# Two-layer graph network: second head's scores, a residual, a weight remainder and the degrees placed elsewhere in the start-up

### What is the reference?

```python
h = relu(layernorm(x))
deg = sum(adj, -1)
x = x + relu(concat(h, (adj @ h) / max(deg, 1e-6)) @ W.T)      # first layer
h = relu(layernorm(x))
q, k, v = h @ Wq.T + bq, h @ Wk.T + bk, h @ Wv.T + bv          # 8 heads of 32
attn = softmax((q @ k.T) * 32**-0.5 * (adj + adj))             # per head, 256 x 256
x = x + concat_heads(attn @ v) @ Wo.T + bo
```

### Which lines change?

- TensorE: in fill(), head 1's scores of batch 0 follow head 0's at once, and batch 2's neighbour product stands ahead of the transposition of batch 1's second norm. The first iteration leaves head 1's scores out.
- VectorE: the remainder of the output weights, which stood in iteration 1, and head 1's masked scores of batch 0 are taken in fill(). The degrees of batch 3 are no longer reduced here.
- ScalarE: sums batch 3's degrees, with the accumulating copy that serves batches 0 to 2. All four write the copy itself to the output buffer in place of a buffer of probabilities.
- GpSimd: head 1's negated maximum of batch 0 and the biased residual of batch 1 are computed in fill(), and no longer in iterations 0 and 1.

```diff
--- before.py
+++ after.py
@@ -603,14 +603,15 @@
                 neighbour_input(number(2))
                 self_product(number(2))
                 scores(number(0), 0)
+                scores(number(0), 1)
                 first_means(number(3))
                 values(number(0))
+                neighbours(number(2))
                 second_norm_transposed(number(1))
-                neighbours(number(2))
 
             def iteration(i):
                 for g in range(0, H, 2):
-                    if head_there(i, g + 1):
+                    if head_there(i, g + 1) and not (g == 0 and at_start(i, 0)):
                         scores(i, g + 1)
                     for head in (g - 4, g - 3):
                         if head_there(i, head):
@@ -762,7 +763,7 @@
                 wait_dma(act, s_adjq, m)
                 wait_count(act, s_deg_max, m, 1, 0)
                 for t in range(T):
-                    end = nc.scalar.activation(probs[HELD - 1][:, t, :], adjq_sb[m[1] % 2][:, t, :], copy,
+                    end = nc.scalar.activation(out_sb[1][:, t, :], adjq_sb[m[1] % 2][:, t, :], copy,
                                                 accum_out=deg[:, t:t + 1])
                 end.then_inc(s_deg, 1)
 
@@ -825,6 +826,8 @@
                         attn_copy(i, g - 4)
                     if g == 3 and there(i, 3):
                         neighbour_input_hi(shifted(i, 3))
+                    if g == 3 and at_start(i, 0):
+                        degrees(number(3))
                     if g == 5 and there(i, 2):
                         second_norm_hi(shifted(i, 2))
                     if g == 7 and there(i, 4):
@@ -1026,8 +1029,10 @@
                 weight_remainders(WV, WO, 5)
                 keys_lo(number(0))
                 second_statistics(number(1))
+                weight_remainders(WO, WO + T, 5)
                 masked_scores(number(0), 0)
                 neighbour_input_lo(number(2))
+                masked_scores(number(0), 1)
                 second_norm(number(1))
                 centre(number(3))
                 degree_inverses(number(2))
@@ -1052,7 +1057,7 @@
                         second_statistics(shifted(i, 2))
                     if g == 1 and head_there(i, 1):
                         inverse_sums(i, 1)
-                    if g == 2 and there(i, 3):
+                    if g == 2 and there(i, 3) and not at_start(i, 0):
                         degrees(shifted(i, 3))
                     if g == 2 and there(i, 1):
                         keys_lo(shifted(i, 1))
@@ -1103,8 +1108,6 @@
                          .then_inc(s_added, 1)
                     if g == 7 and there(i, 4):
                         first_norm_lo(shifted(i, 4))
-                    if g == 0 and at_start(i, 1):
-                        weight_remainders(WO, WO + T, 5)
             fill()
             run(dve, iteration)
 
@@ -1205,13 +1208,15 @@
                 adjacency_split(number(2))
                 second_factor(number(1))
                 negative_maxima(number(0), 0)
+                negative_maxima(number(0), 1)
                 residual_biased(number(0))
+                residual_biased(number(1))
                 first_factor(number(3))
                 adjacency_scaled(number(3))
 
             def iteration(i):
                 for g in range(H):
-                    if g == 0 and there(i) and not at_start(i, 0):
+                    if g == 0 and there(i) and not at_start(i, 0) and not at_start(i, 1):
                         residual_biased(i)
                     if g == 2 and at_start(i, 0):
                         adjacency_split(number(3))
```

### What did one profiled run look like?

The page is one execution under the profiler, slowest core; times in us unless marked ns, Lnnn a source line. Parts: engine busy times, 40 slices in busy tenths (PEclk is TensorE's granted clock), DMA queues, the critical chain, the costliest instruction groups (busy, mean ns, idle before and its releaser), DMA issues.

```text
span 617.3 us, 21517 instructions
## 1 busy us (share of the span) xinstructions
PE 601.9 (98%) x5526; PEld 560.8 (91%) x5526; DVE 546.9 (89%) x2118; ACT 545.8 (88%) x1652; POOL 501.3 (81%) x1065
## 2 busy tenths in 40 slices
PE   8997999999999999999999999999999999999987
PEld 8886999999999999999999999999999999999765
DVE  4788899999999999999999999999999999998763
ACT  4458899999999999999999999999999999998995
POOL 4568788898888889888888988888898888886773
PEclk9999899999999999999999999999999999999999
DMA  8366575666676667667666766766676676645551
GB/s 290 110 165 170 138 184 169 170 183 168 173 187 172 172 166 187 164 169 194 166 170 168 193 164 166 186 171 170 168 199 155 169 187 169 171 119 139 138 121 36
DMA packets 55751, 102.70 MB, mean 166 GB/s; under 512 B 9761, under 2 KB 10018, under 8 KB 55714
## 3 DMA queue, kind: packets, MB, share of 16 engines
q1 hardware_dynamic: 55714, 102.28, 63.3%
HBM read 35.13 MB, written 8.39 MB: 71 GB/s over the span
## 4 chain that ended last, share of the span: by engine, by line
PE 88%; ACT 3%; DVE 2%; issue 2%; POOL 2%; POOLq 0%; DVEq 0%; ACTq 0%
PE ps_front L372 48%; PE ps_t L381 17%; PE ps_s L415 9%; PE ps_ctx L436 9%; ACT probs L675 2%; PE ps_front L381 2%; POOL probs L1137 1%; PE ps_front L580 1%; DVE masked L874 1%; PE ps_s L399 0%; DVE y L861 0%; ACT attn_t_first L690 0%; PE ps_s L372 0%; PE ps_ctx L372 0%; DVE ctxt_lo L1087 0%
## 5 line engine op out<-in xcount | busy, mean ns | idle before, releaser
L1137 POOL TENSOR_SCALAR probs<-probs,inv_sum 128x256 f32<-128x256 f32 x512 | 254.0, 509 | 28.5 <-DVE inv_sum L884 28.2
L675 ACT ACTIVATE probs<-masked,neg_max 128x256 f32<-128x256 f32 x512 | 258.2, 516 | 8.2 <-POOL neg_max L1128 7.3
L874 DVE CUSTOM_DVE_ANT_0 masked<-ps_s,mask 128x256 f32<-128x256 f32 x512 | 194.4, 418 | 14.5 <-PE ps_s L415 7.2
L381 PE MATMUL ps_t<-ident,probs 128*128 128x128 f32 x1024 | 135.1, 274 | 3.7 <-POOL probs L1137 3.2
L381 PEld LDWEIGHTS ps_t<-ident,probs 128*128 128x128 f32 x1024 | 115.8, 141 | 5.5 <-POOL probs L1137 4.5
L415 PE MATMUL ps_s<-kq_stack 96*128 96x256 f32 x504 | 113.2, 306 | 1.8 <-DVE row_max L874 1.8
L675 ACT ACTIVATION_READ_ACCUMULATOR probs<-masked,neg_max 128x1 f32 x512 | 105.8, 207 | 0.0
L690 ACT ACTIVATE attn_t_first<-ps_t 128x512 f32<-128x512 f32 x128 | 75.7, 591 | 25.7 <-PE ps_t L381 25.6
L1128 POOL TENSOR_SCALAR neg_max<-row_max 128x2 f32<-128x2 f32 x256 | 58.5, 229 | 43.1 <-DVE row_max L874 26.2
L415 PEld LDWEIGHTS ps_s<-kq_stack 96*128 96x128 f32 x504 | 77.6, 192 | 3.8 <-DVE row_max L874 2.4
L690 ACT ACTIVATE attn_t_last<-ps_t 128x512 f32<-128x512 f32 x128 | 78.4, 613 | 0.3 <-PE ps_t L381 0.2
(11 more groups left out here) (127 smaller groups left out, 1635.9 us busy)
## 6 DMA issues: line engine op xcount, KB each, us to landing
kq_stack<-kq SPq DMA_DIRECT2D x384, 128.0 KB, 2.4
xt_sb<-xt SPq DMA_DIRECT2D x32, 256.0 KB, 4.1
x_sb<-x SPq DMA_DIRECT2D x32, 256.0 KB, 3.3
adjt_sb<-adjt SPq DMA_DIRECT2D x32, 256.0 KB, 4.2
adjq_sb<-adjq SPq DMA_DIRECT2D x32, 256.0 KB, 2.8
mask<-adjq_sb SPq DMA_DIRECT2D x32, 256.0 KB, 2.3
out<-out_sb SPq DMA_DIRECT2D x31, 256.0 KB, 2.8
w_raw<-w SPq DMA_DIRECT2D x2, 256.0 KB, 4.0
```

The source lines that it names most:

```text
L381: end = nc.tensor.transpose(dst[:, f, t * P:t * P + P], src[:, t, f * P:f * P + P], ident[:, :])
L675: end = nc.scalar.activation(probs[p][:, t, :], masked[p][:, t, :], ACT.Exp, bias=neg_max[:, p, t:t + 1], scale=SCALE2, accum_out=row_sum[ ...
L874: end = v.tensor_tensor_reduce(out=masked[p][:, t, :], in0=ps_s[g % 2][:, t, :], in1=mask[m][:, t, :], scale=1.0, scalar=LOWEST, op0=ALU.m ...
L1137: end = gp.tensor_scalar(probs[p][:, t, :], probs[p][:, t, :], inv_sum[:, p, t:t + 1], 0.0, ALU.mult, ALU.add)
```

### How fast was the old version?

| | |
|---|---|
| median of 3 runs | 618.86 us (616.71 to 619.32) |
| the profiled execution | 619.05 us, span 617.3 us, mean granted clock 0.994 |
| TensorE (PE) matmul busy | 601.9 us, 98% |
| VectorE (DVE) | 546.9 us, 89% |
| ScalarE (ACT) | 545.8 us, 88% |
| GpSimd (POOL) | 501.3 us, 81% |
| chain that ended last, by engine | PE 88%, ACT 3%, DVE 2%, issue 2%, POOL 2% |

### What was predicted before the run?

TensorE was taken to bound the kernel after the start-up. 2.1 us from wait and clock, 0.5 us from the softmax and net zero for the rest gave 2.6 us less than 618.86: 616.3 us, range 613.6 to 619.2.

### What happened to the run time?

New time over old: 0.9946, so faster.

| | before | after |
|---|---|---|
| median | 618.6 us (616.71 to 619.32, 8 runs) | 614.85 us (614.12 to 615.54, 8 runs) |
| profiled execution, span | 619.05 us, 617.3 us | 614.73 us, 612.9 us |
| mean granted clock of that execution | 0.994 | 1.0 |

The medians lie 3.75 us apart. The ratio, estimated over all the executions, is 0.9946 with a 95% interval of 0.9934 to 0.9958: 0.54% faster.

A forecast was written before the change was run, and what follows sets the result against it.

The forecast's parts named there:

- the place: The first 60 us, where batches 0 to 3 are brought in flight and TensorE still waits; the change acts there.
- The wait shrinks by the residual's 1.2 us: TensorE's wait at 59.7 to 61.9 us: batch 1's residual moves to GpSimd's idle fill, so the wait shrinks about 1.2 us.
- The order, the degrees and the remainder cancel: Start-up: VectorE's 0.7 us gains from remainder and degrees offset 0.7 and 0.8 us payments and 1 us later keys; net zero.
- Half a microsecond by the second head's earlier softmax: Start-up: head 1's scores run ahead, its softmax starts about 2 us sooner, an exponential's wait goes; 0.5 us counted.
- The clock, 1.7 us in a bit more than half of the cases: Behind TensorE's wait: the clock's fall to 0.72 for 6 us, costing 1.7 us, is avoided; counted as 0.55 x 1.7.
- The strongest way to the other side, 620.5 us by later keys and stacks: Start-up: batch 1's later keys and ScalarE's degrees delay stacks and exponentials, a new wait drops the clock; 620.5 us; slower: 0.07.

### Why the forecast of 616.3 us fell short of the gain

Measured were 614.85 us against 618.6, 3.75 us less, where 616.3 us, 2.6 us less by the sum, had been forecast, with 613.6 to 619.2 us as the range. The direction, the place and the larger mechanism were right; two terms of the sum were too small. The larger chance, 0.55, had been given to a time within 0.5% and 0.38 to one faster by more; 0.54% with an interval of 0.42 to 0.66% lies on that border.

**The main cause.** TensorE's wait for GpSimd in iteration 1, ahead of the transposition of batch 0's last head, shrank from 2.20 to 0.30 us. Most of that is batch 1's biased residual, taken out of a stretch in which GpSimd had no free time (9.66 of 10 us busy): moved alone it shortened the start-up by 1.36 us and brought 618.04 to 616.24 us; put back alone it lengthened the start-up by 1.34 us, and the kernel took 616.35 us. The wait is 1.90 us of the 2.85 us that the start-up gained; the residual (1.34) and the remainder of the output weights (0.56) make it up.

**The wait shrinks by the residual's 1.2 us: too small.** It shrank by 1.90 us. The step that failed took only the operation that left GpSimd's queue, and valued the remainder of the output weights as 0.7 us of VectorE's own time. That remainder cost GpSimd as well: beside it a pair of scalings took 1.45 us in place of 0.94. With it put back alone the wait was 0.86 us and the start-up 0.56 us longer. The residual's own share is larger than its 1.26 us too: VectorE's part of the residual, freed earlier, no longer runs beside a pair of scalings (1.49 us, now 0.93) but beside a small negated maximum (0.19, now 0.62), which by these rows makes an estimate of 1.39 us. This could have been read before: the rows of the scalings showed 1.45 and 1.49 us beside VectorE's operations with two operands in SBUF, the on-chip memory.

**The order, the degrees and the remainder cancel: wrong.** VectorE was to be so full in the start-up that batch 1's transposition and keys would come 1 us later. The transposition did come 0.85 us later, counted from that of batch 0's second norm (13.18 against 12.33 us), but only because batch 2's neighbour product now runs ahead of it, in the time in which TensorE had waited 0.87 us. Batch 1's keys came 0.4 us earlier (15.19 against 15.60 us). The remainder fitted into VectorE's wait of 0.94 us for the first scores. And head 1's negated maximum now stands ahead of the residuals on GpSimd, which start at 33.82 us, 0.4 us behind VectorE's normalisation of batch 1, where they ran beside nearly all of it before. The normalisation before and after:

```profile
32.45 1.70 DVE L861 TENSOR_SCALAR y<-x,mv,rstd 128x256 f32<-128x256 f32 x2
```

```profile
33.40 0.73 DVE L864 TENSOR_SCALAR y<-x,mv,rstd 128x256 f32<-128x256 f32 x2
```

With the order alone put back it took 1.69 us again, the start-up was 0.94 us longer and the kernel took 615.89 us; about 0.5 us of that, by an estimate from where the normalisation starts, is owed to the remainder in the start-up, which makes GpSimd late then. Operand and result of this operation lie in SBUF; the Trainium skill ("Advanced Engine Details and Errata", VectorE Performance Modes) gives such an operation both of the ports and says that GpSimd and it block each other, which the 0.97 us bear out. The degrees gave 0.50 us of start-up, of which 0.1 us was left at the end: without the earlier degrees TensorE has no wait in iteration 2, with them it loses some 0.3 us there. Why the two go together is open.

**Half a microsecond by the second head's earlier softmax: right in kind, its size not shown.** Its first exponential starts 15.81 us after that mark in place of 17.34, 1.5 us sooner where about 2 were given, and ScalarE's wait of 2.22 us ahead of it is gone. What this alone brings was not tried; it is within the 0.94 us of the order.

**The clock, 1.7 us in a bit more than half of the cases: right in size, its cause in part open.** In the profiled execution 1.50 us came from it, and with the wait filled by dummy matmuls a profiled execution took 10.14 us in place of 11.64 for the same stretch though nothing started earlier. That filling moved the median by only 0.5 us (interval of the ratio 0.9976 to 1.0007), and 13 of 30 executions of the kernel before have a mean clock of 0.998 or more, too high for the fall, so that the wait causes it is made likely and not shown. By the mean clocks it happened in 10 to 17 of 30 executions. Of 30 executions of the kernel before, 17 have a mean granted clock below 0.998 and a median of 618.98 us; the other 13 have a median of 617.27 us. Against these the change gains 2.4 us, what is left of the start-up's 2.85; the other 1.3 us of the 3.75 go with the clock, by this estimate. One other place where it fell is known: 0.88 of full speed in the last 18 us of the profiled execution before, 0.97 after; no time is shown to hang on it. That all 8 executions after are at 0.998 or more, while 2 of 4 are below it with the residual put back and 4 of 8 with it moved alone, was seen but not explained; it may in part be chance.

**The strongest way to the other side, 620.5 us by later keys and stacks:** it did not come about, since the keys came earlier; the new wait in iteration 2 is of 0.3 us and the clock stays at 1.00 behind it. ScalarE took the degrees (45.07 to 45.97 us) mostly in a gap that it had there.

Put back one at a time, the residual, the order, the remainder and the degrees lengthen the start-up by 1.34, 0.94, 0.56 and 0.50 us, 3.34 in all against the 2.85 us that they bring together: with the order put back, the remainder in the start-up costs what it doesn't cost in the kernel after. By the last transposition of a second norm, near 570 us, 0.99, 0.97, 0.25 and 0.15 us are left of the four; three of these kernels, all but the one with the order back, don't lose the 0.3 us of iteration 2. Within the order, the second head's scores and the neighbour product were not tried apart.

### What carries over to other kernels?

Price a moved operation on both engines of a pair that shares a way into memory: find its neighbour's rows beside it, and compare their duration with the same operation's elsewhere. In a start-up, look first for the stretch in which one engine is busy all the time while the bound engine waits, and for an idle stretch of that engine earlier on; what fits there can be gained in full, as the residual's 1.3 us were, though the same wait can come up again an iteration later, as 0.3 us of it did. When a small change is weighed, list the mean clock of every execution first: part of a median's shift can be the clock's falls, which come and go between executions.

### What did the hardware show that was not expected?

- VectorE's normalisation of 2 x 256 columns in SBUF took 1.69 to 1.70 us beside GpSimd's additions of 512 columns, 0.74 us without them and 0.73 us where it had started 0.4 us ahead of them. GpSimd's pairs of scalings took 1.36 to 1.49 us beside VectorE's two-operand work and 0.93 to 0.95 us without; its split of 128 x 512 took 1.27 us, and 1.82 to 1.84 us beside VectorE's remainder.
- Even a tiny operation is held: VectorE's lower bound on the degrees (128 x 2 elements) took 0.15 us alone and 0.68 us beside a residual on GpSimd, and GpSimd's negated maximum of 128 x 2 took 0.19 us, and 0.62 us beside VectorE's residual.
- After 2.2 us of TensorE's waiting the clock was granted at 0.50 (1.2 GHz) from 64 to 66 us in one profiled execution of the kernel before; with waits of 1.67, 0.86, 0.84 and 0.30 us in that place the profiled executions stayed at full clock there. Each is one execution; of the kernel before, 13 of 30 have a mean clock of 0.998 or more, too high for that fall, though the program is the same; their waits are in no trace.
